# Token attention of a two-image kernel: one job ring in PSUM, weights on VectorE, all sums ahead of all probabilities

## The diff under test

All work that goes through PSUM becomes one list of jobs: sums of image 0, the transpose of its logarithms, sums of image 1, then the probabilities of both images, with the transpose of image 1's logarithms just before the end of image 0's. A job takes the next PSUM tile of a ring of three (two for the first four tiles of image 1 and a little more, where the other two hold the accumulators). Groups of sums have up to 960 columns. GpSimd does no additions and no weights: VectorE does all additions, `wid` in one operation over 3136 columns, and the weights of two tiles at once; the sum of the weights over tiles is made once for each image, by two operations. The wide mix runs three tiles behind instead of two, and there are three `prob` and four `wid` buffers instead of two and three. The cut below leaves out declarations, the ScalarE loop over the jobs, and what is only renamed.

```diff
+S_WIDE = 960
 S_GROUPS = []
 for _t in range(TILES):
     _w = N - 128 * _t
-    _n = -(-_w // (2 * BANK))
+    _n = -(-_w // S_WIDE)
     _edges = [128 * _t + -(-_w * _k // _n // 64) * 64 for _k in range(_n)] + [N]
     S_GROUPS += [(_t, _k, _edges[_k], _edges[_k + 1] - _edges[_k]) for _k in range(_n)]
 NS = len(S_GROUPS)
 S_COLS = max(k for _, k, _, _ in S_GROUPS) + 1
+ADDS = [s for s in range(NS) if 0 < S_GROUPS[s][0] < TILES - 1]
 RING = 8
-
-MERGE = 16
-ADDER = [["pool" if t % 3 == 1 and t < MERGE else "dve" for t in range(TILES)], ["pool" if t % 5 in (1, 3) else "dve" for t in range(TILES)]]
-
-S_SLOTS = 20 * NGR
 EARLY = sum(t == 0 for t, _, _, _ in S_GROUPS)
-_at = [EARLY + (NS - EARLY) * q // S_SLOTS for q in range(S_SLOTS + 1)]
-S_AT = [range(*_at[q:q + 2]) if q < S_SLOTS else range(0) for q in range(TILES * NGR)]
-LAG = 2
-S_END = 20
-
-COLUMNS_AT = {}
-_next = 1
-for _q in range(0, NGR * S_END + NGR + 1, 2):
-    _ready = TILES if _q > NGR * S_END else max((S_GROUPS[s][0] for q in range(_q) for s in S_AT[q]), default=0) - LAG + 1
-    COLUMNS_AT[_q] = range(_next, max(_next, _ready))
-    _next = max(_next, _ready)
-for _q in range(NGR * S_END + NGR + 2, TILES * NGR, 2):
-    COLUMNS_AT[_q] = range(0)
+S_END = 0
+COL_LAG = 3
+P_BUFS, W_BUFS = 3, 4
+JOBS = [("s", 0, s) for s in range(NS)] + [("r", 0, 0)] + [("s", 1, s) for s in range(NS)]
+for _q in range(TILES * NGR):
+    JOBS.append(("p", _q // NGR, _q % NGR))
+    if _q == NGR * (TILES - 1) + 1:
+        JOBS.append(("r", 1, 0))
+SECOND = len(JOBS)
+JOBS += [("p", q // NGR, q % NGR) for q in range(TILES * NGR, IMAGES * TILES * NGR)]
+JOB = {job: j for j, job in enumerate(JOBS)}
+LATE_RING = JOB["p", TILES + 4, 0]
+def ring_of(j):
+    if j < SECOND:
+        return j % 3
+    return (j - SECOND) % 2 if j < LATE_RING else (0, 1, 3)[(j - LATE_RING) % 3]
...
+def weight_groups(n):
+    t = n % TILES
+    return [n] if t == TILES - 1 else [n - 1, n] if t % 2 else []
+def weights_through(n):
+    return sum(bool(weight_groups(k)) for k in range(n + 1)) + (not weight_groups(n))
 
 
...
-        prob = [sb(f"b_prob{i}", [128, N]) for i in range(2)]
-        wid = [sb(f"b_wid{i}", [128, N], F16) for i in range(3)]
+        prob = [sb(f"b_prob{i}", [128, N]) for i in range(P_BUFS)]
+        wid = [sb(f"b_wid{i}", [128, N], F16) for i in range(W_BUFS)]
...
+        ring = [ps_p[0], ps_p[1], ps_r, ps_y]
...
+            def free_ring(j):
+                if before_in_ring(j) is not None:
+                    pe.wait_ge(job_out, before_in_ring(j) + 1)
+                if j == LATE_RING + 2:
+                    pe.wait_ge(y_ev, 1)
+            def run(j):
+                kind, a, b = JOBS[j]
+                bank = ring[ring_of(j)]
+                free_ring(j)
+                if kind == "s":
+                    t, _, c0, w = S_GROUPS[b]
+                    similar(in_banks(bank, rows_of(t), w), a, t, K_S, c0, w).then_inc(job_mm, 1)
+                elif kind == "p":
+                    i, t = divmod(a, TILES)
+                    if t == 0 and b == 0:
+                        pe.wait_ge(r_st, 48 * (i + 1))
+                    similar(bank[0:rows_of(t), :, 0:CH], i, t, K_P, b * GR, GR).then_inc(job_mm, 1)
+                else:
+                    pe.wait_ge(rp, a + 1)
+                    pe.transpose(bank[:, 0].bitcast(F16)[0:3 * TILES, 0:128], r_parts[:].rearrange("p a t -> p (a t)"), ident16[:]).then_inc(job_mm, 1)
...
+            def mix(n, k):
+                i, t = divmod(n, TILES)
                 m = rows_of(t)
-                k = piece % 2
-                if piece == 0:
-                    pe.wait_ge(ut_done, n + 1)
-                    pe.wait_ge(p_exp, (n + 1) * NGR)
+                if k == 0:
+                    pe.wait_ge(u_done, i + 1)
+                    pe.wait_ge(job_out, job_done("p", n, NGR - 1))
                     if t == 0 and i:
-                        pe.wait_ge(rt_ev, i + 1)
-                if piece == 2:
-                    pe.wait_ge(w_done, 2 * n + 2)
-                    pe.wait_ge(z_done, n + 1)
-                lhs, rhs = (u_t[n % 3], prob[n % 2]) if piece < 2 else (z16[n % 3], wid[n % 3])
+                        pe.wait_ge(job_out, max(j for j in range(SECOND) if ring_of(j) == 2) + 1)
                 for q in range(4):
                     n0 = (4 * k + q) * CH
-                    end = pe.matmul(y_banks[i][q * C:(q + 1) * C, k, 0:CH], lhs[0:m, :], rhs[0:m, n0:n0 + CH],
-                                    start=t == 0 and piece < 2, stop=t == TILES - 1 and piece >= 2)
-                if piece == 1:
+                    end = pe.matmul(y_banks[i][q * C:(q + 1) * C, k, 0:CH], u_sc[0:m, i, t, :], prob[n % P_BUFS][0:m, n0:n0 + CH],
+                                    start=t == 0, stop=False)
+                if k == 1:
                     end.then_inc(f_mm, 1)
-                if piece == 3:
-                    end.then_inc(y_mm, 1)
+            def mix_wide(n):
+                i, t = divmod(n, TILES)
+                m = rows_of(t)
+                pe.wait_ge(z_done, weights_through(n))
+                for k in range(2):
+                    for q in range(4):
+                        n0 = (4 * k + q) * CH
+                        end = pe.matmul(y_banks[i][q * C:(q + 1) * C, k, 0:CH], z16[0:m, n % 6, :], wid[n % W_BUFS][0:m, n0:n0 + CH],
+                                        start=False, stop=t == TILES - 1)
+                end.then_inc(y_mm, 1)
 
...
+            summed = 1
+            for j in range(JOB["s", 1, 0], len(JOBS)):
+                kind, n, c = JOBS[j]
+                if SECOND > j and ring_of(j) == COL_RING and summed < TILES and kind != "r":
+                    free_ring(j)
+                    at = TILES if kind == "p" and n > S_END + 1 else next(S_GROUPS[JOBS[k][2]][0] for k in range(j, 0, -1) if JOBS[k][0] == "s") - COL_LAG
+                    for t in range(summed, max(summed, at)):
+                        column_sums(1, t)
+                    summed = max(summed, at)
+                run(j)
+                if kind != "p":
+                    continue
+                if c in (1, 2) and n >= 1:
+                    mix(n - 1, c - 1)
+                if c == 3 and n >= 3:
+                    mix_wide(n - 3)
+                    if n - 3 == TILES - 1:
+                        sum_z(0)
+            last = IMAGES * TILES - 1
+            mix_wide(last - 2)
+            mix(last, 0)
+            mix(last, 1)
+            mix_wide(last - 1)
+            mix_wide(last)
             sum_z(IMAGES - 1)
 
...
+            def widen(n):
+                m = rows_of(n % TILES)
+                dve.wait_ge(job_out, job_done("p", n, NGR - 1))
+                if n >= W_BUFS:
+                    dve.wait_ge(y_mm, n - W_BUFS + 1)
+                p = prob[n % P_BUFS][0:m]
+                dve.scalar_tensor_tensor(wid[n % W_BUFS][0:m], p, PSCALE * C1 / C2, p, ALU.add, ALU.mult,
+                                         accum_out=w_sum[0:m, n:n + 1]).then_inc(w_done, 1)
+            def invert(tiles):
+                n0, n1 = tiles[0], tiles[-1] + 1
+                m, k = rows_of(tiles[0] % TILES), weights_through(tiles[-1])
+                i, t0 = divmod(n0, TILES)
+                dve.wait_ge(w_done, n1)
+                dve.tensor_scalar(c_sum[0:m, n0:n1], w_sum[0:m, n0:n1], N * WSCALE, 1 / PSCALE, ALU.add, ALU.mult).then_inc(c_done, 1)
+                dve.wait_ge(c_done, k)
+                dve.reciprocal(over[0:m, n0:n1], c_sum[0:m, n0:n1]).then_inc(over_done, 1)
+                dve.wait_ge(over_done, k)
+                dve.wait_ge(u_done, i + 1)
+                if n0 >= 6:
+                    dve.wait_ge(y_mm, n1 - 6)
+                for n in tiles:
+                    end = dve.tensor_scalar(z16[0:m, n % 6, :], u_sc[0:m, i, n % TILES, :], over[0:m, n:n + 1], None, ALU.mult)
+                end.then_inc(z_done, 1)
+            def sum_weights(i):
+                n0, n1 = i * TILES, (i + 1) * TILES - 1
+                if i:
+                    dve.wait_ge(zs_done, i)
+                dve.tensor_tensor(z_each[:], u_sc[:, i, 0:TILES - 1], over[:, n0:n1, None].broadcast_to([128, TILES - 1, C]), ALU.mult).then_inc(zs_each, 1)
+                dve.wait_ge(zs_each, i + 1)
+                dve.tensor_reduce(z_sum[:, i], z_each[:].rearrange("p t c -> p c t"), AX.X, ALU.add).then_inc(zs_done, 1)
+            for s in ADDS:
+                add_later(dve, 1, s)
+            for n in range(IMAGES * TILES):
+                widen(n)
+                if weight_groups(n):
+                    invert(weight_groups(n))
+                if n == S_END + 1:
+                    add_sums(dve, 1)
+                if n == S_END + 2:
+                    split_sums(dve, 1)
+                if n in (TILES, IMAGES * TILES - 2):
+                    sum_weights(n // TILES if n > TILES else 0)
 
...
-            def second_sum(n):
-
-                m, w = rows_of(n % TILES), w_sum[n % 2]
```

(174 more changed lines are left out.)

123 lines of the change are left out of this document (19 added, 104 removed).

## What the kernel has to compute

```python
def _L1_attn_ref(x, ln_weight, ln_bias):
    xn = x / jnp.maximum(jnp.linalg.norm(x, axis=-1, keepdims=True), 1e-12)
    sim = jnp.einsum('bnd,bmd->bnm', xn, xn) / TEMP          # TEMP = 0.5
    sim = jax.nn.softmax(sim, axis=-1)
    sim = sim + jax.nn.softmax(sim, axis=-2)
    x_neg = jnp.einsum('bnm,bmd->bnd', sim, x)
    y = x - SCALE * x_neg                                    # SCALE = 0.1
    ...                                                      # layer norm of y
```

## Baseline

| | us |
|---|---|
| time, median of 3 runs (lowest, highest) | 613.03 (611.6, 615.71) |
| span of the profiled execution, slowest of 8 cores | 612.0 (fastest 592.4) |
| sums of image 0: first and last exponential | 163.4 to 218.3 |
| handover: logarithms, transpose, send | 218.5 to about 228 |
| probabilities of both images: first and last exponential | 228.2 to 529.7 |
| last `wid` of image 1 ends | 533 |
| last wide mix of image 1 | 537.9 |

### Its profile

How to read it: one execution, slowest core, us unless ns; L and a number is a source line. 1 busy time by engine, 2 the same in 40 slices (tenths; PEclk the granted TensorE clock), 3 DMA queues, 4 the chain that set the end, 5 groups by cost and what they waited for, 6 DMA issues and landing times. The chain is left out here.

```text
span 612.0 us, 8843 instructions; the slowest of 8 cores (592.4 to 612.0 us)
## 1 busy us (share of the span) xinstructions
PE 450.3 (74%) x3258; PEld 219.4 (36%) x3258; DVE 382.6 (63%) x537; ACT 353.3 (58%) x622; POOL 357.7 (58%) x395
## 2 busy tenths in 40 slices
PE   0399999952897868887887788788777777650676
PEld 0277777731545532222232233122111111130354
DVE  4754773527378936677676765677777777558251
ACT  2246884346696778957486564766666666412520
POOL 2362221101146802999999997798888888846100
PEclk9996995555755556978598796998999999955556
DMA  4000000000000000000000000001000000000001
GB/s 133 0 2 2 1 1 1 1 1 0 2 1 1 1 2 1 1 0 2 1 0 2 1 0 2 2 3 26 1 1 1 1 2 1 1 26 0 1 1 54
DMA packets 2159, 4.25 MB, mean 7 GB/s; under 512 B 595, under 2 KB 1349, under 8 KB 2118
## 3 DMA queue, kind: packets, MB, share of 16 engines
q1 hardware_dynamic: 1558, 2.84, 1.6%
q10 hardware_dynamic: 560, 0.86, 0.5%
HBM read 2.04 MB, written 0.82 MB: 5 GB/s over the span
## 5 line engine op out<-in xcount | busy, mean ns | idle before, releaser
L1041 ACT ACTIVATE b_prob<-b_ps_p 128x784 f32<-128x784 f32 (+1 forms) x200 | 159.2, 824 | 99.8 <-PE b_ps_p L869 95.8
L1086 DVE SCALAR_TENSOR_TENSOR b_wid<-b_prob 128x1568 f16<-128x1568 f32 (+1 forms) x100 | 183.1, 1851 | 25.8 <-ACT b_prob L1041 25.8
L869 PE MATMUL b_ps_p<-right,left 99*128 99x392 f16 (+8 forms) x471 | 133.7, 386 | 6.8 <-ACT b_prob L1041 4.4
L1123 POOL TENSOR_SCALAR b_z<-b_u_t,b_over 128x32 f16<-128x32 f32 (+1 forms) x50 | 126.2, 2524 | 18.6 <-DVE b_over L1067 17.8
L869 PEld LDWEIGHTS b_ps_p<-right,left 99*128 99x128 f16 (+2 forms) x471 | 40.0, 115 | 104.6 <-ACT b_prob L1041 59.4
L809 DVE TENSOR_TENSOR b_e_sum_dve<-b_e,b_e_sum_dve 128x832 f32<-128x832 f32 (+11 forms) x60 | 65.8, 1121 | 13.6 <-ACT b_e L992 11.7
L809 POOL TENSOR_TENSOR b_e_sum_pool<-b_e,b_e_sum_pool 128x704 f32<-128x704 f32 (+9 forms) x28 | 52.9, 1898 | 20.6 <-ACT b_e L992 20.4
L230 POOL TENSOR_TENSOR a_prob<-a_prob,a_peak 98x784 f32<-98x784 f32 x16 | 24.0, 1501 | 69.3 <-DVE a_peak L560 69.2
L920 PE MATMUL b_ps_y<-b_prob,b_u_t 128*32 128x392 f32 (+1 forms) x400 | 53.3, 610 | 10.4 <-POOL b_u_t L1143 10.4
L1067 DVE RECIPROCAL b_over<-b_second 128x1 f32<-128x1 f32 (+1 forms) x50 | 8.2, 164 | 78.1 <-POOL b_second L1116 78.0
L869 PE MATMUL b_ps_r<-right,left 96*128 96x416 f16 (+8 forms) x127 | 43.4, 428 | 10.0 <-ACT b_e L992 6.8
(11 more groups left out here) (308 smaller groups left out, 684.4 us busy)
## 6 DMA issues: line engine op xcount, KB each, us to landing
a_x_cm<-x SPq DMA_DIRECT2D x1, 784.0 KB, 6.7
y_cm<-y_out SPq DMA_DIRECT2D x6, 98.0 KB, 2.3
w_sb<-w SPq DMA_DIRECT2D x2, 256.0 KB
out<-d_o_all SPq DMA_DIRECT2D x1, 512.0 KB, 2.7
pack<-c_pack ACTq DMA_DIRECT2D x1, 505.0 KB, 8.8
out<-d_o_all SPq DMA_DIRECT2D x1, 288.0 KB, 3.0
y_cm<-y_out ACTq DMA_DIRECT2D x2, 98.0 KB, 3.0
right<-b_r_row SPq DMA_DIRECT2D x6, 6.2 KB
```

The costliest lines, as they stand in the source:

```text
L869: end = pe.matmul(out[:, a, :], left[i][0:rows, t * 128:t * 128 + m], right[i][0:rows, n0 + a * h:n0 + (a + 1) * h], start=True, stop=True)
L1041: act.activation(prob[n % 2][0:m, c * GR:(c + 1) * GR].rearrange("p (a n) -> p a n", a=2), ps_p[c % 2][0:m, :, 0:CH], ACT.Exp, scale=2 / X ...
L1086: dve.scalar_tensor_tensor(wid[n % 3][0:m, s], prob[n % 2][0:m, s], PSCALE * C1 / C2, prob[n % 2][0:m, s], ALU.add, ALU.mult, accum_out=w_ ...
L1123: pool.tensor_scalar(z16[n % 3][0:m], u_t[n % 3][0:m], over[n % 2][0:m], PSCALE, ALU.mult, ALU.mult).then_inc(z_done, 1)
```

## Measured

The kernel now needs 11.4% less time.

| | before | after |
|---|---|---|
| time, median (lowest, highest), us | 612.96 (611.6, 615.71) | 542.63 (541.57, 543.53) |
| span of the profiled execution, slowest core, us | 612.0 | 541.4 |
| first exponential of the sums, slowest core | 163.4 | 161.3 |
| first exponential of the probabilities | 228.2 | 260.0 |
| last `wid` ends | 533.3 | 462.7 |

The kernel takes 0.8857 of the time before (95% interval 0.8811 to 0.8903), 70 us less. Nearly all of it lies in the token attention: 369.9 - 301.4 = 68.5 us in the profiled executions. In most executions some cores, granted a lower clock ahead of this stage, reach it some 15 us late (161.3 us against 146.9 on two cores of the changed kernel); where none did, the kernel before took 600.4 and 600.9 us, so the experiments also compare the stage itself, core by core.

A forecast was written before the change was run, and what follows sets the result against it. After the change the engines' own work bounds a tile, TensorE at 4.6 us. The changed part goes from 54 + 11 + 305 = 370 to 47 + 47 + 230 + 2 = 326 us, 44 less: 569; predicted 568 us, between 540 and 595.

The forecast's parts named there:

- a loop, and not an engine, set the tile: Image 1's probabilities: no engine full at 5.13 us a tile; a loop with GpSimd's 3.37 us scaling ends last.
- the part of TensorE in the loop: Probabilities: TensorE, in order, is held behind GpSimd's scaling; a wide mix three tiles later helps break the loop.
- the clock, and with it the probabilities: Probabilities after the change: clock taken as 0.8, so 4.6 us a tile, 230 us for 50 tiles.
- the sums: Sums of both images: all additions on VectorE, about 38 us an image under ScalarE's exponentials; 47 us for each image.
- The price of a full TensorE: Probabilities: TensorE needs 3.7 us for a tile at a clock of 1.00.
- VectorE's price: Probabilities, each tile: about 3.3 us for one operation on 3136 columns and 0.4 us for weights.
- The handover of image 0: Between image 0's sums and probabilities: 11 us before, to hide behind the sums of image 1.
- The third PSUM tile and third buffer: Probabilities: three probability buffers and a third PSUM job for most of the time help break the loop; no size given.
- The way to slower: Probabilities all at clock 0.50: 7.5 us a tile, 373 us for fifty, kernel near 710 us; slower had chance 0.07.

The follow-up runs named there:

- the version without GpSimd: Kernel before, with this stage's weights and all additions of the sums on VectorE, none on GpSimd; 569.91 us, ratio 0.9147.

## Review

### Why the prediction was right, and which step missed

The forecast was 568 us, between 540 and 595, faster. Measured were 542.63 us, 0.8857 (0.8811 to 0.8903) of the 612.96 us before. The time lies only 2.6 us inside the lower end of the range.

**The main cause.** GpSimd's small and middling operations waited for VectorE's long ones, and VectorE in turn for GpSimd. A scaling of 128 x 32 values took 0.29 us with VectorE idle and 3.38 us while VectorE made the quadratic form `wid`; after it GpSimd still had five operations to do before VectorE's reciprocal could go on, and in the kernel before VectorE lost 78.0 us to that. Not all of it could come back, since the weights then cost VectorE itself 0.85 us a tile. Moving the weights alone to VectorE gave 585.73 us beside 613.51 us; moving GpSimd's additions as well gave 569.91 beside 617.12. On one core of each, the token attention went from 369.9 to 343.6 and 321.9 us: 26 and 22 us. The last 21 us, to 300.8, is VectorE's shorter list: with `wid` in halves and weights tile by tile put back into the changed kernel, it took 564.38 us and the stage 322.3 us.

**Right: a loop, and not an engine, set the tile.** The forecast said that no engine was full at 5.13 us a tile and that GpSimd's 3.37 us stood in the loop. That held. It listed them beside the two halves of `wid` as if they came one after the other, which would be over 7 us; they run at the same time, and the 3.37 us are 0.29 us of work and a wait for VectorE. That a GpSimd operation stretches so was not in the forecast, though the step that it drew, weights on VectorE, was the right one.

**Wrong: the part of TensorE in the loop.** It was named as "TensorE, in order, held behind it", and a later mix as part of what breaks the loop. With the wide mix one tile later and nothing else changed, the kernel took 612.61 us beside 613.51, and a tile 5.12 us. The loop closes between VectorE and GpSimd alone; TensorE's waits (31.6 us for the weights, 3.3 us in that run) were a consequence. With the weights on VectorE and the wide mix where it was, the kernel gained 28 us. The error cost nothing in the sum, since the change removes both.

**Wrong in size: the clock, and with it the probabilities.** The forecast took a granted clock of 0.8, by the reasoning that a busier TensorE would get the 0.76 of 260 to 300 us. That gave 4.6 us a tile and 230 us. Measured were 202.7 us (260.0 to 462.7) at a clock of 0.95, with stretches of 40 us in which TensorE was busy for 40.00 at 1.00. The 27 us between them are more than the 25 us from 568 to 542.6; the sums took 2.7 us more than forecast. Of the 202.7 us, fifty tiles at 3.76 us make 188; the other 15 are the start, the change of image and the end, for which the sum had no term. The price of a full TensorE, 3.7 us a tile at a clock of 1.00, was right: its mixes of one tile and the next start at 381.68, 385.37 and 389.06 us, 3.69 us apart. Where a full TensorE did get 0.81, on one die of the version without GpSimd, a tile took 4.43 us, so 4.6 was about right for that clock; it is the clock that was not. Busier was not what went with the low clock. In the kernel before, the clock was 1.00 from 250 to 260 us and 0.67 in the next ten, in which TensorE stood for 3.34 us waiting for a GpSimd copy that lay behind two GpSimd additions of 4.10 us together:

```profile
258.42 4.10 POOL L809 TENSOR_TENSOR b_e_sum_pool<-b_e,b_e_sum_pool 128x896 f32<-128x896 f32 x2
...
262.73 0.98 PE L920 MATMUL b_ps_y<-b_prob,b_u_t 128*32 128x392 f32 x8 [3.34 <-POOL b_u_t L1143]
```

The two windows, with start:end, length, busy us (and instructions) of TensorE, its weight loads, VectorE, ScalarE and GpSimd, granted clock, DMA share and GB/s:

```profile
250.00:260.00 10.00, 8.69 (x68) 2.86 (x66) 4.69 (x7) 9.08 (x16) 9.46 (x9) 1.00 0.01 2
260.00:270.00 10.00, 7.27 (x38) 2.36 (x39) 6.70 (x8) 3.78 (x8) 9.46 (x10) 0.67 0.00 0
```

The clock of the kernel before fell from 1.00 to 0.50 (from 2.4 to 1.2 GHz) eight times between 260 and 420 us, and each time TensorE had stood for 1.1 to 4.3 us at a stretch shortly before; in the changed kernel, with the gaps gone, it fell once between the first tiles and the last, at the change of image. The Trainium skill, page "TensorE: Matmul & The Clock Gate", section "What's actually happening", says that the gate follows how busy the array has been; the trace agrees as far as the falls go. It is not the whole account: in image 1 of the kernel before the clock stayed at 1.00 with a gap of 1.36 us in each tile (TensorE busy for 29.07 us of 40), and in the sums of the changed kernel it stayed at 0.50 with TensorE busy for 44.62 us of 47:

```profile
212.00:259.00 47.00, 44.62 (x143) 18.47 (x140) 39.55 (x46) 43.29 (x107) 0.00 (x0) 0.50 0.00 1
```

That the gaps caused the falls was argued from where they stand, and no run took away a gap alone; the cause of the better clock stays open.

**Right: VectorE's price.** 3.3 us for `wid` in one operation and 0.4 us for weights were forecast; 3.34 from start to start and 0.41 us were measured, and the tile is 3.76 us. That VectorE, and not TensorE at 4.6 us, would be the last to end was not forecast. Little of VectorE's work hides: with `wid` in halves and weights for each tile, 0.52 us more on VectorE for each tile, 26 us for fifty, came out as 22 us. But the lead over TensorE's 3.69 us is small. TensorE kept that spacing through nearly all of both images, so a quicker VectorE alone would gain at most some 0.07 us a tile, 3 us in all (an estimate from the two spacings; no run has it).

**Right: the sums.** 47 + 47 + 2 us were forecast from the first exponential to the first of the probabilities; it was 98.7 us (161.3 to 260.0). VectorE was busy for 41 us of each image's sums, where 38 were forecast. The handover of image 0 hides there, as forecast. But the new order brings nothing by itself: with the sums of image 1 woven back into the first 16 tiles the kernel took 542.06 us.

**The third PSUM tile and third buffer** were named beside the rest with no price. Put back to two, they cost 9.5 us (552.08). They seem to be needed because `wid` is one operation: with `wid` in halves, the old kernel without GpSimd, with two of each, had a stage of 321.9 us and the changed one, with three of each, 322.3. That is read across two kernels that differ in more, and no run settles it.

**The way to slower** was that the clock would stay at 0.50. It does in both stages of sums (0.52 and 0.50) and did not in the probabilities (0.95).

### What to carry to other kernels

A tiny GpSimd operation that lasts as long as VectorE's operation beside it is a wait for VectorE, not work; look for its duration where VectorE is idle, and if VectorE waits for its result in turn, the pair is a loop that a later consumer can't break. Moving such work to VectorE can pay even where VectorE is already one of the busiest engines (28.36 us of 40 in image 1): 28 us came from giving it more to do. A low mean clock in a stage whose TensorE has gaps may be a result of the gaps and is not to be carried over to a version without them.

### What the runs showed of the hardware

- GpSimd's 128 x 32 scaling: 0.29 us with VectorE idle, 3.38 us across two VectorE operations of 1.77 and 1.79 us issued on end; it got no turn between them. GpSimd's other multiplication of 128 x 32, with an f32 result and 0.24 us with VectorE idle, did get one: it took 1.66 us and ended with the first of two.
- It also goes the other way: with GpSimd adding beside it, a VectorE half of `wid` with a median of 1.79 us took up to 3.76 us, without GpSimd at most 1.82 us; an addition of 128 x 704 values on VectorE took 1.15 us on average in the kernel before and 0.89 us in the changed one.
- From start to start, one VectorE operation of 3136 columns took 3.34 us and two of 1568 took 3.43 us: the joining itself saves 0.09 us. Most of the 0.52 us for each tile comes from the weights, 0.85 us for one tile against 0.82 us for two.
- On all eight cores of the changed kernel TensorE ran at a granted clock of 1.00 from 300 to 340 us while busy for 40.00 us of 40; but in one execution of the version without GpSimd, all four cores of one die had a clock of 0.81 from 400 to 460 us with TensorE full, and a tile took 4.43 us (core 2), while cores of the other die had 1.00 and 4.28 us. The Trainium skill, page "TensorE: Matmul & The Clock Gate", section "Seeing it yourself", names a peak-current limiter that gives 13/16 of the clock once three cores of a die run dense matmuls; by that, the trace agrees in the level, as 13/16 is 0.81, and in that it holds for a whole die. It does not agree in when: all the cores of both dies were as full in the changed kernel, and none was held at 0.81.
